# Zeroing, weight scales, expert choice and the last norm of a two-block model, moved between the engines of one core

## The edit

Zeroing is shared: GpSimd clears eight blocks, ScalarE and VectorE two each; before, GpSimd cleared twelve. Constants come in two packed arrays. W2 and the second W1 load after the seventh group of mode products instead of the fourth. All five peaks go through one round of scales, the first two reductions stand between the mode combinations, and half of the W2 low split moves into the loop. In the tail the token sums are matmuls, the experts are chosen on the second softmax's logits, TensorE reads their numbers into registers and addresses the weights itself, the last softmax of two becomes one Tanh, the four batches' blocks of one choice run one after another, the down weights are centred beforehand so that the last norm needs no mean, and two residuals are added by TensorE. The diff is cut to these parts.

```diff
-KEEP = {"DFT": 3, "L1": 12, "X3": 6, "conv": 4, "choice": 8, "gates": 2, "bias": 1}
+KEEP = {"DFT": 8, "L1": 12, "X3": 6, "conv": 4, "L2": 8, "choice": 6}
...
+        rmean = lg0[:, :, 0:B]
+        xsL = regG[:, 6528:7040].bitcast(F16).rearrange("p (t a c) -> p t a c", t=PAIR, a=2)
...
-        tsb = [Wm[3][:, i * CH:(i + 1) * CH] for i in range(4)]
+        tsb = [regU[:, i * CH:(i + 1) * CH] for i in range(4)]
...
+        def magnitude(dve, i):
+
+            raw = wsplit[i][0]
+            nc.vector.tensor_reduce(amax[:, i:i + 1], raw, mybir.AxisListType.XY if raw.ndim == 3 else X, ALU.max,
+                                    apply_absolute_value=True).then_inc(amax_ok, 1)
...
             softmax_in(row(3), 3)
+            step(v.max(row(11), row(3)))
+            v.max_index(ridx[:, :], row(11), row(3)).then_inc(choice_ok, 1)
+            dve.wait_ge(choice_ok, 1)
+            taken = []
+
+            def vector_bias(b):
+                taken.append(dve.value_load(ridx[b:b + 1, 1:2], min_val=0, max_val=E1 - 1))
+                v.tensor_copy(f1bx[:, b, 1:2], f1b[:, bass.ds(taken[b], 1)]).then_inc(f1b_ok1, 1)
+
+            vector_bias(0)
             dve.wait_ge(rt_exp, 4)
             step(softmax_out(row(5), row(6), 3))
-            step(v.max(row(11), row(6)))
-            step(v.max_index(ridx[:, :], row(11), row(6)))
-            softmax_in(row(11, 2), 6)
-            dve.wait_ge(rt_exp, 6)
-            step(softmax_out(row(8, 2), row(12, 2), 6))
+            step(v.max(row(12), row(6)))
+            v.tensor_tensor(rc[:, 7:8], rt[:, 12, 0:1], rt[:, 12, 1:2], ALU.subtract).then_inc(pair_dif, 1)
             step(v.tensor_copy(rc[:, 8:10], ridx[:, 0:2]))
             io = tab[0:B, C_IOTA:C_IOTA + E1]
-            step(v.tensor_scalar(row(13), io, rc[:, 8:9], rt[:, 12, 0:1], ALU.is_equal, ALU.mult))
-            step(v.tensor_scalar(row(14), io, rc[:, 9:10], rt[:, 12, 1:2], ALU.is_equal, ALU.mult))
-            step(v.tensor_tensor(row(9), row(13), row(14), ALU.add))
+            v.tensor_scalar(row(13), io, rc[:, 8:9], None, ALU.is_equal)
+            v.tensor_scalar(row(14), io, rc[:, 9:10], None, ALU.is_equal)
+            vector_bias(1)
+            dve.wait_ge(pair_th, 1)
+            step(v.tensor_scalar(row(15, 2), tab[0:B, C_SIGN:C_SIGN + 2], rc[:, 10:11], 0.5, ALU.mult, ALU.add))
+            step(v.tensor_scalar(row(13), row(13), rt[:, 15, 0:1], None, ALU.mult))
+            v.scalar_tensor_tensor(out=row(9), in0=row(14), scalar=rt[:, 15, 1:2], in1=row(13), op0=ALU.mult, op1=ALU.add)
             v.tensor_tensor(row(10).rearrange("p (b k) -> p b k", k=2),
                             eye4[:, :].rearrange("p (b k) -> p b k", k=E1)[:, :, 0:2],
-                            rt[:, 12, 0:2].unsqueeze(1).to_broadcast([B, B, 2]), ALU.mult).then_inc(rt_ok, 1)
+                            rt[:, 15, 0:2].unsqueeze(1).to_broadcast([B, B, 2]), ALU.mult).then_inc(rt_ok, 1)
+            vector_bias(2)
+            vector_bias(3)
             dve.wait_ge(rt_ps, 5)
-            step(v.tensor_copy(tws[:, 0:2 * B], PC[:, CH:CH + 2 * B]))
-            v.tensor_copy(wdT[:, :], PC[0:E1, 0:P]).then_inc(rt_ok, 1)
-            dve.wait_ge(f2_in, 16)
+            v.tensor_copy(wdT[:, :], RT[0:E1, P:2 * P]).then_inc(rt_ok, 1)
+            v.tensor_copy(tws[:, 0:2 * B], RT[:, 24:24 + 2 * B]).then_inc(rt_ok, 1)
+            dve.wait_ge(rt_ok, 5)
             for b in range(B):
-                e = dve.value_load(ridx[b:b + 1, 0:1], min_val=0, max_val=E1 - 1)
-                v.tensor_copy(f1x[:, b, 0, :, :], f1s[:, :, bass.ds(e * HID, HID)])
-                v.tensor_copy(f1bx[:, b, 0:1], f1b[:, bass.ds(e, 1)])
-                v.tensor_scalar(f2x[:, b, 0, :], f2[:, bass.ds(e, 1), :].rearrange("p a c -> p (a c)"),
-                                tws[:, 2 * b:2 * b + 1], None, ALU.mult).then_inc(sel_ok0, 1)
+                v.tensor_scalar(f2x[:, b, 1, :], f2[:, bass.ds(taken[b], 1), :].rearrange("p a c -> p (a c)"),
+                                tws[:, 2 * b + 1:2 * b + 2], None, ALU.mult).then_inc(sel_ok1, 1)
             dve.wait_ge(rt_ps, 6)
-            step(v.tensor_copy(bia[:, :], PC[:, 0:C]))
-            v.tensor_tensor(xh3, xh3, bia[:, :].unsqueeze(1).to_broadcast([P, NT, C]), ALU.add).then_inc(rt_ok, 1)
-            dve.wait_ge(rt_ok, 5)
+            v.tensor_copy(bia[:, :], RT[:, 2 * P:2 * P + C]).then_inc(rt_ok, 1)
+            dve.wait_ge(rt_ok, 6)
+            for k in (2, 3, 0, 1):
+                tokens = xh3[:, k * PAIR:(k + 1) * PAIR, :]
+                v.tensor_tensor(tokens, tokens, bia[:, :].unsqueeze(1).to_broadcast([P, PAIR, C]), ALU.add).then_inc(bias_ok, 1)
...
             load_input(0)
-            sp.dma_start(eye[:, :], t["eye"]).then_inc(eye_in, 16)
-            load_input(1)
-            sp.dma_start(dft[:, :], t["dft"]).then_inc(dft_in, 16)
-            load_input(2)
-            load_input(3)
+            sp.dma_start(early[:, :], t["early"]).then_inc(tab_in, 16)
+            for k in range(1, NT // PAIR):
+                load_input(k)
+            sp.dma_start(pfw, t["pct_fwd"]).then_inc(leg_in, 16)
             sp.dma_start(quad[:, :], t["quad"]).then_inc(leg_in, 16)
-            sp.dma_start(pfw, t["pct_fwd"]).then_inc(leg_in, 16)
-            sp.dma_start(tab[:, :], t["table"]).then_inc(tab_in, 16)
...
             sp.dma_start(w1r, t["w1"]).then_inc(split_in, 16)
             sp.dma_start(gwr[:, :], t["gate_w"]).then_inc(split_in, 16)
+            sp.wait_ge(mode_ps, 7)
             sp.dma_start(w2r, t["w2"]).then_inc(w2_in, 16)
             sp.dma_start(f1r, t["f1_w"]).then_inc(f1_in, 16)
...
-            turn_peaks(0)
             turn_back(3)
-            spread_peaks(0)
+            turn_peaks()
+            spread_peaks()
...
+                if u < 2:
+                    pe.wait_ge(w_lo, 4)
+                    pe.wait_ge(conv0_ok, 3 + u)
+                if u == E0:
+                    pe.wait_ge(w_lo, 5)
...
+            def token_sum(k):
+
+                for j in range(PAIR):
+                    last = mm(RT[0:C, 0:B], xh3[:, k * PAIR + j, :], tab[:, C_MEAN:C_MEAN + B],
+                              start=(k == 0 and j == 0), stop=False)
+                return last
...
+            pe.wait_ge(t_ok, 2 * NP_ * E0)
+            token_sum(0)
+            token_sum(1)
+            keep_clock(KEEP["L2"])
+
+            pe.wait_ge(ln_xh, ln_use["L2"] + 1)
+            token_sum(2)
+            pe.wait_ge(rmean_ok, 1)
+            for j in range(PAIR):
+                last = mm(RT[0:C, 0:B], xc[ln_set["L3"]][:, j, :], rmean[:, j, :], start=False, stop=(j == PAIR - 1))
             last.then_inc(rt_ps, 1)
...
+            pe.wait_ge(choice_ok, 1)
...
             def ffn_hidden(n):
-                half, b, k = n // 8, n % 8 // 2, n % 2
+                half, k, b = n // 8, n % 8 // 4, n % 4
                 if half == 0:
-                    pe.wait_ge((sel_ok0, sel_ok1)[k], b + 1)
+                    chosen[b, k] = pe.value_load(ridx[b:b + 1, k:k + 1], min_val=0, max_val=E1 - 1)
                 if n >= 4:
                     pe.wait_ge(fh_ok, n - 3)
                 bank = PA[:, (n % 4) * CH:(n % 4 + 1) * CH]
                 xv = XT3[:, half * 16:half * 16 + 16, b * W:(b + 1) * W]
-                mm(bank, f1x[:, b, k, 0, :], xv, start=True, stop=False)
-                mm(bank, f1x[:, b, k, 1, :], xv, start=False, stop=True).then_inc(fh_ps, 1)
-
-            def ffn_down(i):
-
-                pe.wait_ge(fh_ok, 8 * (i // 2) + 8)
-                for h in range(8 * i, 8 * i + 8):
-                    for k in range(2):
-                        for b in range(B):
-                            last = mm(PC[32 * b:32 * b + 32, h * C:(h + 1) * C],
-                                      hidF[i // 2 * 8 + b * 2 + k][:, h % 16 * W:(h % 16 + 1) * W], f2x[:, b, k, :],
-                                      start=(k == 0), stop=(k == 1))
-                last.then_inc(fy_ps, 1)
-
-            for n in range(12):
+                ws = bass.ds(chosen[b, k] * HID, HID)
+                mm(bank, f1s[:, 0, ws], xv, start=True, stop=False)
+                mm(bank, f1s[:, 1, ws], xv, start=False, stop=True).then_inc(fh_ps, 1)
+
+            def ffn_residual(k):
+
+                pe.wait_ge(bias_ok, k - 1)
+                mm(FY[k], eye[:, :], xh3[:, k * PAIR:(k + 1) * PAIR, :], start=True, stop=False)
+
+            def ffn_down(half, k):
+
+                pe.wait_ge((sel_ok0, sel_ok1)[k], B)
+                pe.wait_ge(fh_ok, 8 * half + 4 * k + 4)
+                for h in range(16 * half, 16 * half + 16):
+                    for b in range(B):
+                        last = mm(FY[h // PAIR][32 * b:32 * b + 32, h % PAIR * C:(h % PAIR + 1) * C],
+                                  hidF[8 * half + 4 * k + b][:, h % 16 * W:(h % 16 + 1) * W], f2x[:, b, k, :],
+                                  start=(half == 0 and k == 0 and h % PAIR == 0),
```

(212 more changed lines are left out.)

171 lines of the change are left out of this document (73 added, 98 removed).

## The computation

```python
x = x + _L0_conv_ref(_ln_c(x), L0_conv_weights, L0_conv_pct, L0_conv_w)   # spherical: DFT, Legendre, modes, back
t = _to_tokens(x)
t = t + _L0_ffn_ref(_ln_t(t), gate_w, gate_b, w1, w2, w3)                  # 16 experts, top 2 by token, silu(h1)*h2
x = _from_tokens(t, x)
x = x + _L1_conv_ref(_ln_c(x), L1_conv_w, L1_conv_pruning_mask)            # 3 x 3, sign weights
t = _to_tokens(x)
t = t + _L1_ffn_ref(_ln_t(t), Wr, br, W1, b1, W2, b2, gamma, beta)         # below

logits = jnp.mean(x, axis=1) @ Wr + br                 # L1_ffn: one choice of experts for a whole batch
routing_weights = jax.nn.softmax(logits, axis=-1)
expected_loads = routing_weights.sum(axis=0) * (N / B)
scale = jnp.where(expected_loads > capacity, capacity / expected_loads, 1.0)
routing_weights = jax.nn.softmax(routing_weights * scale, axis=-1)
top_w, top_i = jax.lax.top_k(rw_tok, K)                # K = 2
top_w = jax.nn.softmax(top_w, axis=-1)
h = jax.nn.gelu(jnp.einsum('nd,edf->enf', xf, W1) + b1[:, None, :], approximate=False)
y = jnp.einsum('enf,efd->end', h, W2) + b2[:, None, :]
out = jnp.einsum('ne,end->nd', w_dense, y).reshape(B, S, D)
out = _layer_norm(out + x, gamma, beta)
```

## Where the time went without the edit

| What | Value |
|---|---|
| Time, median of 3 runs | 359.66 us (357.25 to 361.56) |
| Profiled execution | 359.69 us, span 357.8 us, mean TensorE clock 0.939 |
| Busy over the span | TensorE 287.7 us (80%), VectorE 269.3, GpSimd 218.6, ScalarE 189.4 |
| 124 to 291 us, expert loop | TensorE 161.38 of 167 us busy, clock 1.00 |
| 302 to 316 us | TensorE 6.96, VectorE 10.01 of 14 us, clock 0.82 |
| 316 to 328 us, choice of experts | TensorE 8.54, VectorE 6.72 of 12 us, clock 0.65 |
| 328 to 341 us, Gelu and down | TensorE 12.14, ScalarE 12.21 of 13 us, clock 1.00 |
| 341 to 358 us, last norm and store | TensorE 3.50, VectorE 13.04 of 17 us, clock 0.72 |

### Profiler output for the unedited kernel

The page is one execution under the profiler, slowest core; times in us unless marked ns, Lnnn a source line. Parts: engine busy times, 40 slices in busy tenths (PEclk is TensorE's granted clock), DMA queues, the critical chain, the costliest instruction groups (busy, mean ns, idle before and its releaser), DMA issues.

```text
span 357.8 us, 7147 instructions
## 1 busy us (share of the span) xinstructions
PE 287.7 (80%) x2678; PEld 145.7 (41%) x2678; DVE 269.3 (75%) x499; ACT 189.4 (53%) x285; POOL 218.6 (61%) x200
## 2 busy tenths in 40 slices
PE   4556658449899798999998998998999987458940
PEld 4556546435233232432452332452323546344540
DVE  5899315999879958889668889648998456865596
ACT  4877326565456345564734655635564635346941
POOL 7853712000898599885968785973979930083073
PEclk9986989979999999999999999999999999858995
DMA  5999710002974385541585440764331000000002
GB/s 181 423 416 367 256 56 27 0 2 69 387 298 136 90 328 178 176 142 36 160 320 167 149 147 10 252 243 157 113 126 59 2 1 2 0 2 1 4 33 89
DMA packets 14842, 50.11 MB, mean 140 GB/s; under 512 B 2644, under 2 KB 3544, under 8 KB 13400
## 3 DMA queue, kind: packets, MB, share of 16 engines
q1 hardware_dynamic: 14808, 49.66, 38.5%
HBM read 48.34 MB, written 1.31 MB: 139 GB/s over the span
## 4 chain that ended last, share of the span: by engine, by line
PE 42%; DVE 15%; ACT 5%; issue 3%; DVEq 0%; POOL 0%; ACTq 0%; POOLq 0%
PE PC L696 12%; PE PA L682 6%; PE PA L683 5%; PE PA L686 4%; PE PA L687 3%; PE PC L648 3%; DVE Wm L1382 2%; PE PC L686 2%; ACT regU L1061 2%; PE PC L687 1%; DVE stats L1189 1%; PE PC L814 1%; ACT Wm L1001 1%; PE PC L606 1%; DVE res L1332 1%
## 5 line engine op out<-in xcount | busy, mean ns | idle before, releaser
L1118 POOL TENSOR_TENSOR regL<-Wm 128x512 f32<-128x512 f32 x114 | 149.8, 1343 | 57.8 <-DMA Wm<-gate_rows 28.0
L1001 ACT ACTIVATE Wm<-PA,inv 128x512 f32<-128x512 f32 x128 | 87.1, 687 | 86.0 <-PE PA L683 85.7
L1382 DVE SCALAR_TENSOR_TENSOR Wm<-PA,inv,Wm 128x512 f32<-128x512 f32 x86 | 63.0, 744 | 27.1 <-ACT Wm L1001 23.7
L696 PE MATMUL PC<-regL,w 128*64 128x512 f32 x256 | 68.6, 617 | 2.8 <-ACT regL L951 1.8
L682 PE MATMUL PA<-regL,w1s 128*128 128x512 f16 x128 | 49.7, 388 | 1.2 <-DVE w2s L344 0.9
L683 PE MATMUL PA<-regL,w1s 128*128 128x512 f16 x128 | 49.1, 383 | 0.0
L1382 DVE SCALAR_TENSOR_TENSOR Wm<-PC,inv,Wm 128x512 f32<-128x512 f32 x42 | 31.2, 744 | 11.8 <-ACT Wm L1001 10.9
L686 PE MATMUL PA<-regL,w2s 128*128 128x512 f16 x86 | 33.1, 385 | 3.2 <-DVE Wm L1382 3.2
L682 PEld LDWEIGHTS PA<-regL,w1s 128*128 128x128 f16 x128 | 12.7, 99 | 55.8 <-ACT Wm L1001 43.9
L687 PE MATMUL PA<-regL,w2s 128*128 128x512 f16 x86 | 32.9, 382 | 0.0
L696 PEld LDWEIGHTS PC<-regL,w 128*64 128x64 f32 x256 | 12.9, 135 | 30.0 <-issue 23.8
(11 more groups left out here) (225 smaller groups left out, 537.5 us busy)
## 6 DMA issues: line engine op xcount, KB each, us to landing
Wm<-gate_rows SPq DMA_DIRECT2D x63, 512.0 KB, 4.2
Wm<-in_modes SPq DMA_DIRECT2D x8, 1024.0 KB, 14.2
Wm<-in_w SPq DMA_DIRECT2D x2, 1024.0 KB, 6.3
res<-in_x SPq DMA_DIRECT2D x4, 256.0 KB, 3.9
w2s<-in_pct_inv SPq DMA_DIRECT2D x1, 1024.0 KB, 9.1
out<-res SPq DMA_DIRECT2D x4, 256.0 KB, 2.5
w1s<-in_pct_fwd SPq DMA_DIRECT2D x1, 512.0 KB, 7.5
w<-in_w SPq DMA_DIRECT2D x1, 512.0 KB
```

The costliest lines, as they stand in the source:

```text
L696: last = mm(yp[C * half:C * half + C, :], w3[:, e, :], hid[(2 * it + half) % HSL], start=(e == 0), stop=(e == E0 - 1))
L1001: acti(ssb[u % 4], h1p[u % 2], ACT.Silu, scale=inv[:, S_W1:S_W1 + 1]).then_inc(silu_ok, 1)
L1118: nc.gpsimd.tensor_tensor(hid[u % HSL], tsb[u % 4], gbc[it % RING][:, half * CH:(half + 1) * CH], ALU.mult).then_inc(hid_ok, 1)
L1382: v.scalar_tensor_tensor(out=tsb[u % 4], in0=h2p[u % 3], scalar=inv[:, S_W2:S_W2 + 1], in1=ssb[u % 4], op0=ALU.mult, op1=ALU.mult).then_in ...
```

## Measured

Run time went down by 3.6%.

The changed kernel takes 346.45 us (346.04 to 346.59, 4 runs) against 359.57 us before (357.25 to 361.56, 4 runs): a ratio of 0.9636 with a 95% interval of 0.9577 to 0.9694, or 13.1 us less. The profiled execution took 346.52 us over a span of 344.4 us, at a mean TensorE clock of 0.958.

A forecast was written before the change was run, and what follows sets the result against it. The matmul-filled expert loop was taken to keep its length, so only the stretches before and after it could move: 359.66 - 5.5 (front) - 9.8 (tail) = 344.4 us, predicted as 344.5 us, range 339.5 to 350 us.

The forecast's parts named there:

- The loop's length stays: Expert loop: full of matrix multiplications and hardly entered by the change, so its length was expected to stay.
- One round of peaks: Before the first expert matmul: the second round's reductions and scales leave the path, partly hidden already; credited 4 us.
- Zeroing: Before the loop: zeroing spread over three engines frees VectorE's small cast and its spectrum copies sooner; credited 1.5 us.
- The front: Stretch before the first expert matmul: zeroing at 1.5 us and peaks at 4 us, together 5.5 us less.
- The first Gelu: Tail: without token sums in the path, with experts chosen from logits and addressed by register, it starts 6.3 us earlier.
- Gelu train and last norm: Tail: the train loses 1.5 us to two residual matmuls, the stretch after the last sum gains 5 us.
- The way to the other side: Whole kernel: gate rows and instruction loading cancel the front's gain, register reads and a table reload the tail's; 360 us.

## Review

### Why the prediction was right, and where its terms were off

The forecast was 344.5 us with a range of 339.5 to 350 us; the kernel takes 346.45 us, 13.1 us less than before where 15.1 us was forecast. That the sum came so close is in part luck: two terms that were too small (by 2.6 and 0.9 us) made up for most of one that had the wrong sign (5.3 us).

**The main cause.** Two stages shrank: from the first turn of the spectrum to the first expert matmul, 25.74 us to 19.59 us (-6.15 us), and from the last convolution to the first Gelu, 19.98 us to 12.80 us (-7.18 us). Together that is all of the 13.1 us; the earlier start of the mode products (-2.69 us) and the shorter last norm (-2.55 us) were about used up by a Gelu train that grew from 12.31 us to 16.68 us. In the first stage it is the single round of weight peaks: with two rounds again the stage grew by 4.76 us. In the second it is the shorter way through the choice of experts, of which putting the choice back behind the weights cost about 1.8 us; the rest of it is read from the traces and was not undone alone.

**The loop's length stays.** Right: from the first expert matmul to the end of the last convolution 228.63 us before and 229.18 us after, so that what the front gained went through to the end. In two other traces with the same loop it took 231.4 and 231.5 us; why is not shown.

**One round of peaks, credited with 4 us.** Right in mechanism and size: with the two rounds back at their places, the stage to the first expert matmul lasted 24.35 us, 4.76 us more, and the kernel took 349.54 us. The half weight split moved into the loop is 1.28 us by its row; it was not tried alone.

**Zeroing, credited with 1.5 us.** The link was seen rightly: with GpSimd zeroing alone again, VectorE's small cast took 4.67 us instead of 0.21 us, and the mode products started at 28.77 us instead of 25.86 us. The Trainium skill, GPSIMD Engine Reference, section Specifications, says that GpSimd's interfaces to on-chip memory are shared with VectorE, which contend in some forms of VectorE instruction; the 0.21 and 4.67 us of this cast agree. What failed is the step from there to the total: that kernel took 345.17 us, no more than the changed one, because the stage of the mode products lasted 20.62 us instead of 25.17 us. The end of that stage is not set by its start. TensorE stands still in it for 1.6 to 4.6 us with no engine to wait for, and goes on 2.1 to 2.8 us after a block moves on the instruction queue: at 40.65 us in the changed kernel and at 40.80 us with the zeroing put back, though the stage began 2.9 us later there. The clock made a difference behind it: the 73 matmuls behind the stop took 4.97 us at a granted clock of 0.51 in the changed kernel, near the lower of its two levels (1.2 GHz, the upper being 2.4 GHz), and 2.70 us at 1.00 with the zeroing put back. With the load of W1 issued two groups later the stop fell from 4.57 us to 2.11 us, the stage from 25.10 us to 22.26 us and the kernel from 347.68 us to 344.36 us. The load is not shown to be the only cause, since with two rounds of peaks and the load in its old place the same stop took 1.62 us.

**The front, 5.5 us in all.** Too small: the last convolution ended 8.1 us earlier. The stage with the peaks gave 6.15 us. The mode products' earlier start of 2.69 us is in that difference too, but it can't be booked as a gain of the zeroing: with the zeroing back on GpSimd the stage behind it ended at 49.39 us, earlier than the 51.03 us of the changed kernel.

**The first Gelu, 6.3 us earlier.** Slightly small: 7.18 us. Token sums on TensorE bring the mean 2.0 us nearer to the convolution (8.93 us to 6.90 us), and from mean to Gelu it takes 5.90 us instead of 11.05 us. With the choice made to wait for the weights it took 7.85 us, so the early choice is about 1.8 us of those 5.15. With copies of the chosen weights in place of the register reads this stage stayed as it was (6.06 us). The rest was not undone alone: in the trace it is the third softmax, the weight broadcasts and scalings that stood before the first hidden block, and two tiny VectorE steps that took 1.03 and 0.52 us while GpSimd added beta and take 0.22 and 0.16 us now.

**Gelu train and last norm, credited with 3.5 us.** This is the step that failed. The forecast charged 1.5 us for two residual matmuls up to the third of four sums (which it called the last) and credited 5 us behind it. In the changed kernel TensorE finishes the third sum, so the start of its squares, 331.95 us, stands for it here. Measured so, the first part grew by 3.9 us (15.46 to 19.35 us) and the second shrank by 2.1 us (11.6 to 9.5 us): a loss of 1.8 us. The train's growth was undersized because the residuals (1.98 us) were not the only work put between hidden blocks. Before, one down block stood ahead of the last four hidden blocks, and ScalarE waited 0.49 us for it; now a down block of 1.99 us stands in front of the residuals there, a wait of 2.78 us, and another one ahead of hidden block 8, a wait of 1.44 us. ScalarE's copy of the last transposed tiles, 1.02 us, now falls between the second and the third Gelu as well, and the first eight Gelus take 6.38 us instead of 5.46 us. With all hidden blocks ahead of the residuals, and one down block left among them, the train fell by 2.11 us. In the norm, the trace shows VectorE waiting 1.53 us for GpSimd's power, then 1.74 us for a product that takes 0.69 us elsewhere while GpSimd adds, with the squares of the third group done at 332.5 us and their sum behind in VectorE's queue until 335.77 us. That order was not tried.

**The way to the other side.** It asked for nothing gained in front, because gate rows and instruction loading still pin the loop, and for register reads and a table reload to eat the tail. Neither came: the first expert matmul came 8.6 us earlier, the Gelu table was loaded once, at 309.90 us, and Tanh ran with no further load. Instruction loading, if that is what the stops are, did hold TensorE in the mode stage, ahead of the loop.

### What to carry to other kernels

When a stage is moved forward, look at what ends the next stage before booking the gain: here a stop of TensorE that goes with instruction loading ended it, and 2.9 us of earlier start paid nothing, while moving a large load to a later place went with a gain of 3.3 us. A stop can cost twice: behind the longer ones the granted clock was about half, and the next matmuls took nearly twice as long. Work put into the queue of an engine that feeds another in a train costs the gaps it opens in the train, so price each block between two feeding blocks, not the one that is new in name. A choice can be taken from the logits as soon as their order is known, and its weights may follow while the chosen work already runs.

### What was not expected of the hardware

- TensorE stopped for 1.0 to 4.6 us among the mode products, waiting for nothing that the trace shows. In all ten traces it went on from its last long stop there 2.1 to 2.8 us after a block moved on the instruction queue; in the changed kernel and its variants that block came between 35 and 40 us, and the stage took 20.1 to 25.8 us. Even with data queues empty (319 us, with the chosen weights copied together) a stop of 1.72 us went with one. The two stops stand behind the same matmuls in every trace of the changed kernel and its variants but one: with five idle matmuls fewer they stand ten matmuls later. That the block is what TensorE waits for is inferred from these places and times and from the run with the later load. The Trainium skill, Runtime: NRT & Kernel Launch, section Instruction fetch mechanics, has the cost of crossing such a block as mostly hidden; in these traces it is not, and the measurement decides.
- The granted clock was lower behind the longer stops: behind the stops of 3.40 and 4.57 us in the two traces of the changed kernel it was 0.51 and 0.56 over the next 73 matmuls or so, behind those of 1.72 us (zeroing back on GpSimd) and 1.62 us (two rounds of peaks) it was 1.00. In the first of the four it had begun to fall ahead of the stop (0.57 over 34.92 to 37.25 us), so the stop is not shown to be the only reason.
- The granted clock over 17.6 to 21.4 us, in the Legendre matmuls, was 0.59 of full speed before, a mean between its two levels of 1.2 and 2.4 GHz, and 1.00 in every variant of the changed kernel, also with three idle matmuls ahead or with the zeroing put back. What lowered it before stays open.
- A cast of 128 x 128 elements took 4.67 us beside GpSimd's zeroing and 0.21 us without it.
